# Second biases of the experts: fp32 product against a stacked high and low product

### What does this kernel compute?

```python
gate_scores = softmax(einsum('btc,ce->bte', x, Wg) + bg)
h = relu(einsum('btc,ech->bteh', x, W1) + b1)
expert_out = einsum('bteh,ehc->btec', h, W2) + b2          # b2: 8 x 256
topk_scores, topk_idx = top_k(gate_scores, 2)
top_probs = softmax(topk_scores)
out = sum(take(expert_out, topk_idx) * top_probs)          # over the two chosen experts
h = layernorm(h + out)
```

### What does the change do?

Both operands of the bias product are split into high and low parts and stacked along the contraction, 3 x 40 = 120 rows: high gates on high biases, high gates on low biases, low gates on high biases. The gates are split in `make_gates` before they are turned (one copy that rounds, one subtraction). The biases are loaded four times 8 rows for each tile (20 small transfers where there were 5) into cleared parts of `att_prod`; ScalarE rounds 120x1280 numbers after the fifth dense relu; VectorE makes the three groups with one `scalar_tensor_tensor` of 120x1280, put between `split_hidden(6)` and `first_low(3, 1)`. GpSimd makes the column of signs at the start, and clears 120x2560 numbers where it cleared 40x1280. Each of the five bias products is then one fp32r matmul of 120 rows.

```diff
+        group_sign = sb("group_sign", [P, 1])
...
-        gates_t = sb("gates_t", [T * E, P])
-        b2_wide = sb("b2_wide", [T * E, T, C])
+        GROUP = T * E
+        gates_t = sb("gates_t", [3 * GROUP, P], F32R)
+        b2_wide = sb("b2_wide", [3 * GROUP, T, C], F32R)
+        gates_wide = sb("gates_wide", [P, 3, GROUP], F32R)
...
+        b2_raw, b2_middle = att_prod[0:3 * GROUP, 1], att_prod[0:3 * GROUP, 2]
...
             for i in range(T):
-                sp.dma_start(b2_wide[i * E:(i + 1) * E, i, :], b2).then_inc(b2_loaded, 16)
+                for dst, g in ((b2_raw, 0), (b2_raw, 1), (b2_raw, 2), (b2_middle, 1)):
+                    at = g * GROUP + i * E
+                    sp.dma_start(dst[at:at + E, i, :], b2).then_inc(b2_loaded, 16)
...
                 split_high(1, 1, j)
+                if j == 4:
+                    act.wait_ge(b2_loaded, 16 * 4 * T)
+                    nc.scalar.activation(b2_wide[:], b2_raw, ACT.Copy).then_inc(b2_high_done, 1)
...
-                    nc.tensor.transpose(psum[0:T * E, GATE_BANK, 0:P], gates.rearrange("p t e -> p (t e)"), ident[:]
+                    nc.tensor.transpose(psum[0:3 * GROUP, GATE_BANK, 0:P],
+                                        gates_wide.rearrange("p g n -> p (g n)").bitcast(F32), ident[:]
...
                 if n == 2:
-                    pe.wait_ge(b2_loaded, 16 * T)
+                    pe.wait_ge(b2_split, 1)
...
+            link(nc.gpsimd.memset(group_sign[:], 1.0))
+            link(nc.gpsimd.affine_select(...))   # -1 from row 40 on
+            nc.gpsimd.affine_select(...)         # +1 again from row 80 on
...
-            nc.gpsimd.memset(chosen[:, T, :], 0.0)
-            nc.gpsimd.memset(b2_wide[:], 0.0).then_inc(b2_cleared, 1)
+            pool.wait_ge(values_summed, T)
+            link(nc.gpsimd.memset(att_prod[0:3 * GROUP, 1:3], 0.0))
+            nc.gpsimd.memset(chosen[:, T, :], 0.0).then_inc(b2_cleared, 1)
...
                 V.tensor_tensor(gates[:], g8[:, 0], g8[:, 5], ALU.add).then_inc(gates_done, 1)
+                dve.wait_ge(gates_done, 1)
+                all_gates = gates.rearrange("p t e -> p (t e)")
+                link(V.tensor_copy(gates_wide[:, 0:2], all_gates.unsqueeze(1).broadcast_to([P, 2, GROUP])))
+                settle()
+                V.tensor_tensor(gates_wide[:, 2], all_gates, gates_wide[:, 0].bitcast(F32), ALU.subtract
+                                ).then_inc(gates_split, 1)
...
             split_hidden(6)
+            dve.wait_ge(b2_high_done, 1)
+            dve.wait_ge(sign_made, 1)
+            V.scalar_tensor_tensor(out=b2_wide[:], in0=b2_wide[:].bitcast(F32), scalar=group_sign[0:3 * GROUP, 0:1],
+                                   in1=b2_middle, op0=ALU.mult, op1=ALU.add).then_inc(b2_split, 1)
             first_low(3, 1)
             split_hidden(7)
```

More of the change, by code:

```diff
@@ L354, in build @@
         b2_loaded = sem("b2_loaded")
+        b2_high_done = sem("b2_high_done")
+        b2_split = sem("b2_split")
+        gates_split = sem("gates_split")
+        sign_made = sem("sign_made")
         w_hi_done = sem("w_hi_done")
@@ L1303, in _ @@
                 if j == 3:
-                    pe.wait_ge(gates_done, 1)
+                    pe.wait_ge(gates_split, 1)
                     pe.wait_ge(rows_found, 1)
-                    nc.tensor.transpose(psum[0:T * E, GATE_BANK, 0:P], gates.rearrange("p t e -> p (t e)"), ident[:]
+                    nc.tensor.transpose(psum[0:3 * GROUP, GATE_BANK, 0:P],
+                                        gates_wide.rearrange("p g n -> p (g n)").bitcast(F32), ident[:]
                                         ).then_inc(gates_turned, 1)
@@ L1417, in _ @@
             nc.gpsimd.tensor_copy(slot_no[:], slot_i[:]).then_inc(late_made, 1)
+            link(nc.gpsimd.memset(group_sign[:], 1.0))
+            link(nc.gpsimd.affine_select(out=group_sign[:], in_=group_sign[:], compare_op=ALU.is_gt, fill=-1.0, base=GROUP,
+                                         pattern=[[0, 1]], channel_multiplier=-1))
+            nc.gpsimd.affine_select(out=group_sign[:], in_=group_sign[:], compare_op=ALU.is_gt, fill=1.0, base=2 * GROUP,
+                                    pattern=[[0, 1]], channel_multiplier=-1).then_inc(sign_made, 1)
             nc.gpsimd.iota(iota8i[:], pattern=[[1, E]], base=0, channel_multiplier=0).then_inc(consts_made, 1)
@@ L2267, in _ @@
             dve.wait_ge(gates_turned, 1)
-            V.tensor_copy(gates_t[:], psum[0:T * E, GATE_BANK, 0:P]).then_inc(gates_t_copied, 1)
+            V.tensor_copy(gates_t[:], psum[0:3 * GROUP, GATE_BANK, 0:P]).then_inc(gates_t_copied, 1)
             first_low(1, 1, signal=False)
```

### Where does the old version spend its time?

How to read it: one execution, slowest core, us unless ns; L and a number is a source line. 1 busy time by engine, 2 the same in 40 slices (tenths; PEclk the granted TensorE clock), 3 DMA queues, 4 the chain that set the end, 5 groups by cost and what they waited for, 6 DMA issues and landing times.

```text
span 371.6 us, 6982 instructions
## 1 busy us (share of the span) xinstructions
PE 350.1 (94%) x2310; PEld 308.1 (83%) x2310; DVE 269.7 (73%) x594; ACT 185.4 (50%) x473; POOL 165.7 (45%) x204
## 2 busy tenths in 40 slices
PE   8899999999999999998998996999999999999895
PEld 8798988979898988886555555899998999999784
DVE  2832344879578575866777997857788999997976
ACT  1565555556556565555362211342344777676531
POOL 4542246762744556646101400634652344446843
PEclk9999999999999999999999996998999999999999
DMA  8970052288990000060003003000236376474222
GB/s 300 414 221 3 1 197 84 113 273 230 338 330 3 3 0 3 2 226 0 2 3 111 1 3 113 0 6 30 87 105 239 116 238 208 149 255 143 68 75 71
DMA packets 30334, 44.21 MB, mean 119 GB/s; under 512 B 3824, under 2 KB 25056, under 8 KB 30304
## 3 DMA queue, kind: packets, MB, share of 16 engines
q1 hardware_dynamic: 29344, 41.18, 33.4%
q0 software_dynamic: 960, 2.64, 2.3%
HBM read 33.78 MB, written 10.04 MB: 118 GB/s over the span
## 4 chain that ended last, share of the span: by engine, by line
PE 65%; DVE 22%; issue 5%; ACT 4%; POOL 2%; DVEq 0%; ACTq 0%; POOLq 0%
PE psum L1081 18%; PE psum L1002 16%; PE psum L1220 4%; PE psum L986 4%; PE psum L1260 4%; PE psum L1245 4%; PE psum L1038 3%; PE psum L1206 3%; DVE h_hi L2146 3%; DVE h_lo L2148 3%; PE psum L932 2%; PE psum L1139 2%; DVE w_lo L2131 1%; PE psum L975 1%; POOL rs L1423 1%
## 5 line engine op out<-in xcount | busy, mean ns | idle before, releaser
L1637 DVE TENSOR_TENSOR patch_lo<-psum,patch_hi 126x384 fp32r<-126x384 f32 x72 | 31.9, 484 | 55.0 <-ACT patch_hi L683 55.0
L1002 PE MATMUL psum<-conv_hi,patch_hi 126*128 126x258 f32 x180 | 54.0, 300 | 0.0
L1540 POOL TENSOR_TENSOR w_lo<-w_raw,w_hi 128x512 fp32r<-128x512 f32 x23 | 32.3, 1405 | 45.8 <-ACT w_hi L837 45.7
L1433 POOL TENSOR_TENSOR redsum<-redsum,cen 128x258 f32<-128x258 f32 x32 | 25.7, 803 | 60.6 <-ACT cen L693 60.6
L1002 PE MATMUL psum<-conv_hi,patch_lo 126*128 126x258 f32 x180 | 51.1, 284 | 0.0
L1002 PE MATMUL psum<-conv_lo,patch_hi 126*128 126x258 f32 x180 | 50.9, 283 | 0.0
L1002 PEld LDWEIGHTS psum<-conv_lo,patch_hi 126*128 126x128 f32 x180 | 34.2, 190 | 0.0
L1002 PEld LDWEIGHTS psum<-conv_hi,patch_hi 126*128 126x128 f32 x180 | 34.1, 189 | 0.0
L1002 PEld LDWEIGHTS psum<-conv_hi,patch_lo 126*128 126x128 f32 x180 | 34.0, 189 | 0.0
L722 ACT ACTIVATE kv<-psum 128x512 f32<-128x512 f32 x36 | 21.6, 599 | 24.0 <-PE psum L1081 24.0
L693 ACT ACTIVATE cen<-psum 128x258 f32<-128x258 f32 x36 | 13.9, 387 | 39.1 <-PE psum L1002 39.1
(11 more groups left out here) (336 smaller groups left out, 1027.6 us busy)
## 6 DMA issues: line engine op xcount, KB each, us to landing
w_raw<-in_L_ffn_W_dram SPq DMA_DIRECT2D x14, 1024.0 KB, 5.4
lines<-in_x_dram SPq DMA_DIRECT2D x6, 1764.0 KB, 8.1
x_rows<-zeros SPq DMA_DIRECT2D x1, 3770.0 KB, 20.9
y_rows<-zeros SPq DMA_DIRECT2D x1, 3072.0 KB, 23.2
x_block<-x_rows SPq DMA_DIRECT2D x6, 260.0 KB, 4.4
y_rows<-y_block SPq DMA_DIRECT2D x4, 256.0 KB, 5.9
out_dram<-h SPq DMA_DIRECT2D x5, 128.0 KB, 1.7
conv_raw<-in_L_tok_conv_w_dram SPq DMA_DIRECT2D x1, 588.0 KB, 3.9
```

Source lines behind the costliest of these rows:

```text
L1002: last = nc.tensor.matmul(dst, p, w, start=(m == 0), stop=(m == len(passes) - 1))
L1433: nc.gpsimd.tensor_tensor(redsum[:, w % 2, :], redsum[:, w % 2, :], cen[:, t % CEN_RING, :], ALU.add).then_inc(red_summed, 1)
L1540: nc.gpsimd.tensor_tensor(lo(u), raw, hi(u).bitcast(F32), ALU.subtract).then_inc(pool_lo_done, 1)
L1637: V.tensor_tensor(patch_lo[0:K, t % 2, a:b, :], psum[0:K, PATCH_BANK[(2 * t + g) % 3], 0:(b - a) * P].rearrange("p (k t) -> p k t", t=P), ...
```

### How fast was the old version?

| | |
|---|---|
| median of 3 runs | 373.39 us (371.66 to 373.88) |
| profiled execution: time, span | 373.63 us, 371.6 us |
| TensorE busy | 350.1 us, 94% of the span |
| VectorE busy | 269.7 us, 73% |
| ScalarE busy | 185.4 us, 50% |
| GpSimd busy | 165.7 us, 45% |
| granted TensorE clock | 0.984 of full speed |
| chain that ended last | TensorE 65%, VectorE 22%, issue 5% of the span |
| waits of ScalarE's dense relu (L819) for TensorE, 245 to 296 us | 17.7 us in 6 waits |
| wait of GpSimd for its first image lines, until 9.19 us | 3.93 us |
| clearing of `b2_wide` on GpSimd (40x1280), at 243.25 us | 1.16 us |
| wait of GpSimd for a high part, until 250.62 us | 4.75 us |

### What was predicted before the run?

The prediction took TensorE alone to bound the last two blocks and the sums before the layer norm. 373.4 us less 2.4 us gain plus 1.1 us cost gave 372.1 us, range 370.0 to 374.7 us.

### Faster or slower?

Run time stayed within half a per cent, down by 0.37%.

The changed kernel took 371.26 us (median of 11 runs, 370.06 to 372.63), the kernel before 372.25 us beside it (11 runs, 371.66 to 374.1). The ratio is 0.9963, 95% interval 0.9946 to 0.9980: a gain of 1.4 us, between 0.7 and 2.0 us (the two medians are 1.0 us apart). The profiled execution took 371.26 us, its span is 369.5 us.

A forecast was written before the change was run, and what follows sets the result against it.

The forecast's parts named there:

- Where the change acts: Last two blocks and sums before the layer norm, 348 to 362 us: TensorE alone bounds; tiles 1, 2, 3 give 2.1 us.
- Why a product is 0.7 us long: Around the bias of tile 1: 1.06 us with two fp32 passes and type changes, 0.36 us at full rate.
- Tile 3 on the path: The bias product of tile 3 stands on TensorE's chain of waits, a gain of about 0.7 us.
- tile 4: Its bias product lies behind VectorE's layer norm statistics, so it gains 0 us.
- Tile 0: Its bias product, at 334.7 us, lies where VectorE and TensorE take turns on the chain: gain 0.3 us.
- The cost of VectorE's build: 1280-column operation ahead of the last dense split: about 1.5 us against 0.52 us slack, cost 0.9 to 1.2 us.
- strongest case against itself: VectorE's long operation meets GpSimd's work, ends 2.5 us late, pushes what follows; end gain shrinks to 1 us: 375 us.
- What fell into waits: ScalarE's copy (about 1.3 us), gate split, longer clearing and sign column fit into waits of ScalarE, VectorE and GpSimd.

### Why was the prediction right in its sum and wrong in several of its steps?

The prediction was 372.1 us, a gain of 1.3 us on 373.4 us (the three runs at hand then), with a range of 370.0 to 374.7 us. Measured were 371.26 us beside 372.25 us, ratio 0.9963 (0.9946 to 0.9980), a gain of 1.4 us. The time itself lay 0.8 us below the forecast, as the kernel before took 372.25 us in its 11 runs and not 373.4 us.

**The main cause.** Three of the five products of the second biases, those of tiles 0, 1 and 2, stand on TensorE's chain, and each became 0.6 to 0.7 us shorter; of that, the larger part came from the number of rows, 120 in place of 40, and not from the fp32 type. One operation of VectorE, which builds the split biases, took 0.8 us back. Padding the old fp32 product with zeros to 120 rows, and doing nothing else, gave ratio 0.9967 (0.9954 to 0.9981), the gain of the whole change; running the changed kernel's full-rate product over its first 40 rows alone gave 1.0005 (0.9983 to 1.0027), none of it, or 0.999 at an equal clock (an estimate).

Two by two, the distance in us from the matmul before the bias product of tile 1 to the second one behind it (three plain steps are 0.36):

| | 40 rows | 120 rows |
|---|---|---|
| fp32 | 1.06 (before) | 0.67 |
| full rate | 0.74 | 0.36 (changed) |

The rows are worth 0.38 to 0.39 us at either type, the type 0.31 to 0.32 us at either number of rows.

**Where the change acts: right for tiles 1 and 2.** The prediction had the products on TensorE's own chain in the last two blocks. From TensorE's last wait for VectorE to the first addition of the tail the kernel before took 14.11 us, the changed one 12.69 us. The 1.42 us are twice the 0.70 us that were read from the rows for tiles 1 and 2. TensorE alone bound this stretch before; in the changed kernel it did so up to 358.2 us, behind the products of tiles 1 and 2, so that VectorE took nothing of their gain.

**Why a product is 0.7 us long: the step that failed first.** The prediction put the whole distance down to "two fp32 passes and the changes of type between them". The sum didn't suffer, as 0.7 us was measured from row to row. But the reason was wrong for more than half of it: 0.31 us is the type, 0.39 us the 40 rows among products of 128 rows. The profile of before had the answer. Timeline of TensorE in the kernel before, around the bias product of tile 1 and around `acc`, which goes into the same sums as an fp32 product of 128 rows (`x2` marks the two passes of an fp32 product):

```profile
351.97 0.28 PE L1260 MATMUL psum<-w_hi,h_lo 128*128 128x256 f32 x1
352.18 0.70 PE L1267 MATMUL psum<-b_wide,gates_t 40*128 40x256 f32 x2
352.81 0.38 PE L1245 MATMUL psum<-xb_hi,w_hi 128*128 128x256 f32 x1
353.03 0.28 PE L1245 MATMUL psum<-xb_lo,w_hi 128*128 128x256 f32 x1
...
362.46 0.28 PE L1278 MATMUL psum<-xb_lo,xt_lo 128*128 128x256 f32 x1
362.58 0.60 PE L1285 MATMUL psum<-acc,ident 128*128 128x256 f32 x2
362.83 0.47 PE L1276 MATMUL psum<-xb_hi,xt_lo 128*128 128x256 f32 x1
363.13 0.28 PE L1278 MATMUL psum<-xb_lo,xt_lo 128*128 128x256 f32 x1
```

Behind the start of `acc`'s product the next matmul starts 0.25 us later, behind that of the 40-row product 0.63 us; from the matmul before to the second one behind there are 0.67 us and 1.06 us. The page "TensorEngine Tiling (Array Packing)" of the Trainium skill, section "Key Properties", says that a change of the tiling mode drains TensorE. The runs agree so far as they show a gap on both sides of a 40-row product (0.21 us from the start before it in place of 0.12 us, and a longer one behind it), at either type; that the mode is what changes, no trace here shows.

**Tile 3 on the path: wrong, 0.6 us too much.** The chain of waits names its product before the change, and the prediction took that as its price, 0.7 us. It was a near tie. The high and low split of the last block on ScalarE and VectorE (`xb_hi`, `xb_lo`) ends at nearly the same time. Timeline of VectorE, first in the kernel before, then in the changed one:

```profile
360.94 1.07 DVE L2207 SCALAR_TENSOR_TENSOR xb_lo<-psum,row_gate,xb_hi 128x256 fp32r<-128x256 f32 x2 [1.22 <-ACT xb_hi L864]
362.55 0.42 DVE L2303 TENSOR_TENSOR acc<-psum,acc 128x256 f32<-128x256 f32 x1 [0.54 <-PE psum L1278]
...
358.87 1.06 DVE L2233 SCALAR_TENSOR_TENSOR xb_lo<-psum,row_gate,xb_hi 128x256 fp32r<-128x256 f32 x2 [0.54 <-ACT xb_hi L874]
360.41 0.42 DVE L2333 TENSOR_TENSOR acc<-psum,acc 128x256 f32<-128x256 f32 x1 [0.48 <-PE psum L1291]
```

The tail began 1.61 us after the start of `xb_lo` before, and 1.54 us after it in the changed kernel, whose chain goes through this split and no longer through the product of tile 3. With the products of tiles 3 and 4 alone in fp32, the stretch of 12.69 us took 12.70 us; with all products on 40 rows at full rate the 1.54 us stayed. So tile 3 gave 0.1 us or less. For tile 4, 0 us were forecast, and right.

**Tile 0: too small.** The prediction counted 0.3 us for it, an estimate; from the last dense outer products to TensorE's last wait for VectorE, 70.0 us before were 69.4 us after, 0.6 us. Profiles with the same full-rate product of tile 0 spread over 69.4 to 69.7 us there, since VectorE, GpSimd and TensorE take turns in it, so this term is known to 0.3 us only.

**The cost of VectorE's build: in the right place, somewhat too large, its duration off.** Forecast were 1.5 us for the operation that builds the split biases, 0.52 us of slack, 0.9 to 1.2 us of delay, 1.1 us in the sum. The operation took 2.58 us, from 273.83 us on, and the delay was 0.8 us. GpSimd makes the low part of another weight at the same time, in the changed kernel and in the kernel before:

```profile
273.12 1.93 POOL L1560 TENSOR_TENSOR w_lo<-w_raw,w_hi 128x512 fp32r<-128x512 f32 x1 [0.61 <-ACT w_hi L847]
...
274.00 1.94 POOL L1540 TENSOR_TENSOR w_lo<-w_raw,w_hi 128x512 fp32r<-128x512 f32 x1 [1.32 <-ACT w_hi L837]
```

In the changed kernel it ended at 275.05 us, and the build 1.36 us later: the rest, 1.2 us, was waiting for GpSimd, which in the kernel before lay on the operation behind it (1.78 us there, 0.68 us now). With the build left out the 1.78 us came back. The page "SBUF — State Buffer" of the Trainium skill, section "SBUF: two separate sides", calls the ports that the two engines share an exclusive lock, held for a whole instruction, for a VectorE operation with two inputs in SBUF against a GpSimd one that reads SBUF; the trace agrees: VectorE's operation started 0.7 us behind GpSimd's and ended 1.34 to 1.36 us behind it in all five profiles with the build, and the 0.7 us operation at this place in the kernel before ended 0.55 us behind it. From one split's low part to the next rounding VectorE took 3.84 us (273.09 to 276.93 us), against 3.04 us before (273.97 to 277.01 us), of which 0.52 us were idle. So the net addition was about 1.3 us, and 0.8 us less the slack. From the first to the last dense outer products the eight profiles took, in us, with the build and without it:

| | no build | build |
|---|---|---|
| clock falls in it | 25.53, 25.45 | 26.28, 26.29, 26.31 |
| it doesn't | 24.61 | 25.39, 25.39 |

The build costs 0.8 us, the fall of the clock 0.9 us. The prediction's strongest case against itself had the operation meet GpSimd's work, end 2.5 us late and push all that follows. It met that work, but the last dense outer products came no later than before: the wait was moved, not added.

**The sum, from the runs.** 1.4 us for tiles 1 and 2, 0.6 us for tile 0, nothing for tiles 3 and 4, less 0.8 us: 1.2 us, against the 1.3 us that were forecast and 1.4 us (0.7 to 2.0 us) measured. That the forecast sum came so close is luck: tile 3 was counted 0.6 us too high, tile 0 0.3 us too low and the cost of the build 0.3 us too high, and the three cancel. Of the gain on three products, about 0.9 us is the type (3 x 0.31), and the build that the type needs costs 0.8 us. The split by itself about paid for itself; the rows that it brought along are the gain.

**What fell into waits, as forecast.** ScalarE's copy took 1.27 us, GpSimd's clearing 2.23 us, the gate split two operations of 0.2 us. None of them is in the chain. From the first product of the router's scores to the first dense outer product, the stretch with the clearing and the loads of the biases, there were 12.63 us before (240.26 to 252.89 us) and 12.64 us in the changed kernel (240.30 to 252.94 us). The almost equal starts prove less by themselves, as the clock differed ahead of them: the first 24 matmuls took 4.45 us before and 5.24 us in the changed kernel, and from 225 to 235 us the granted clock was 0.66 before and 0.83 in the changed kernel.

### What carries over to other kernels?

Read what a product costs from start to start, including the neighbours, and compare it with another product in the same trace that differs in one property only (here 128 rows in fp32 against 40 rows in fp32), before its price is put down to its type. A short contraction between full ones cost somewhat more than the fp32 type (0.39 against 0.31 us): zeros below it gave that back, with no new work on another engine. And what the chain of waits names is a price only if nothing else ends at the same time: look at what the next waiter would have waited for.

### What did the runs show of the hardware?

- A matmul of 40 rows among matmuls of 128 rows cost 0.38 us more than one of 120 rows, at full rate as in fp32, although its own weight load took 183 ns, against 188 ns with 120 rows. Which number of rows between 40 and 120 begins to cost wasn't tried.
- In all eight profiles TensorE waited 0.8 us for VectorE, until 252.6 to 253.6 us. In five of them, of kernels with and without the change, the granted clock fell from 2.4 to 1.2 GHz at the end of this wait or up to 1.0 us later. In the other three (the changed kernel, the one with tiles 3 and 4 in fp32, the padded one) TensorE had waited as long, and the clock stayed at 2.4 GHz. Each fall cost 0.9 us, two thirds of what the change gains: the two single profiles, before and changed, would have given a gain of 2.1 us.
